# Expert gate-and-up product with the weights stationary, and a recurrent state kept as two heads above two heads

## The diff under test

In the expert loop VectorE copies the tile's gate and up weights to a fixed place (WT, two turns), which lies where the routing's TIH was. TensorE multiplies with blocks of WT stationary and the tokens moving, so the result comes out transposed, and H times SiLU is written straight to HT. The transposes of H, their copy and one stage of the pipeline are gone.

In the mixer the state ST8 and SE are 128 x 256: heads 0 and 1 on partitions 0 to 63, heads 2 and 3 on partitions 64 to 127. The output's part is two products of 64 rows, the new state two products of 64 columns into the right half of bank 2, which the G product uses too, with new waits for that.

```diff
-        TIH = sb("TIH", [P, NT, MT], stack=moe)
+        WT = sb("WT", [P, 2, KT, 2 * F], stack=moe)
+        TIH = WT[:, :, :, :].rearrange("p a k f -> p (a k f)")[:, 0:NT * MT].rearrange("p (t m) -> p t m", t=NT)
...
-        ST8 = sb("ST8", [P, DI], stack=mam)
-        SE = sb("SE", [P, DI], stack=mam)
+        ST8 = sb("ST8", [P, DI // 2], stack=mam)
+        SE = sb("SE", [P, DI // 2], stack=mam)
+        SMH = sb("SMH", [P, TB, SH // 2], stack=mam)
...
                 def decay_state(b, c):
                     pool.wait_ge(st_done, b * TB + c + 1)
-                    pool.tensor_tensor(by_head(SE[:, :]), by_head(ST8[:, :]), heads(1, c), ALU.mult).then_inc(se_done, 1)
+                    pool.tensor_tensor(SE[:, :].rearrange("p (h c) -> p h c", h=SH // 2), ST8[:, :].rearrange("p (h c) -> p h c", h=SH // 2),
+                                       SMH[:, c, :].unsqueeze(2).to_broadcast([P, SH // 2, SP_DIM]), ALU.mult).then_inc(se_done, 1)
...
-                for t, u in steps(pe, MT, 3, 8):
+                for t, u in steps(pe, MT, 2, 8):
...
                     if live(t - 1, MT):
                         v = (u - 1) % 2
-                        e = pe.value_load(EID[0:1, ds(t - 1, 1)], min_val=0, max_val=NE - 1)
                         pe.wait_ge(xrT_out, i - 1 + 3)
                         pe.wait_ge(h_done, i - 1 + 1)
-                        for kt in range(KT):
-                            mm = pe.matmul(ps[:, 2 + v, :], XRT[:, v, kt, :], WGU[:, ds(e, 1), kt, :].rearrange("p a f -> p (a f)"),
-                                           start=(kt == 0), stop=(kt == KT - 1))
+                        pe.wait_ge(wt_done, i - 1 + 1)
+                        for m in range(2 * FT):
+                            for kt in range(KT):
+                                mm = pe.matmul(ps[:, 2 + v, m * P:(m + 1) * P],
+                                               WT[:, v, kt, m * P:(m + 1) * P],
+                                               XRT[:, v, kt, :], start=(kt == 0), stop=(kt == KT - 1))
                         mm.then_inc(gu_ready, 1)
                     if live(t - 2, MT):
                         v = (u - 2) % 2
+                        e = pe.value_load(EID[0:1, ds(t - 2, 1)], min_val=0, max_val=NE - 1)
                         pe.wait_ge(h_done, i - 2 + 3)
-                        pe.wait_ge(hT_out, i - 2 + 1)
-                        for ft in range(FT):
-                            mm = pe.transpose(ps[:, 4 + v, ft * P:(ft + 1) * P], H[:, v, ft * P:(ft + 1) * P], ident[:, :])
-                        mm.then_inc(hT_ready, 1)
-                    if live(t - 3, MT):
-                        v = (u - 3) % 2
-                        e = pe.value_load(EID[0:1, ds(t - 3, 1)], min_val=0, max_val=NE - 1)
-                        pe.wait_ge(hT_out, i - 3 + 3)
-                        pe.wait_ge(y_out, i - 3 + 1)
+                        pe.wait_ge(y_out, i - 2 + 1)
...
                     pe.wait_ge(gm_done, t + 1)
+                    if c >= 2:
+                        pe.wait_ge(st_done, t)
                     pe.matmul(ps[:, 2, 0:P], XC[:, SH, tok], CZ[:, tok], start=True, stop=True).then_inc(g_ready, 1)
...
-                    pe.matmul(ps[:, 4, :], CZ[:, c * P:(c + 1) * P], ST8[:, :], start=True, stop=True).then_inc(yoff_ready, 1)
-                    pe.matmul(ps[:, 5, :], BCT[:, c % 2, :], XDEC[:, c % 2, :], start=True, stop=True).then_inc(st_ready, 1)
+                    tok = slice(c * P, (c + 1) * P)
+                    pe.matmul(ps[:, 4, DI // 2:DI], CZ[0:SN, tok], ST8[0:SN, :], start=True, stop=True)
+                    pe.matmul(ps[:, 5, 0:DI // 2], XC[SN:P, SH, tok], ST8[SN:P, :], start=True, stop=True).then_inc(yoff_ready, 1)
+                    if c < TB - 1:
+                        pe.wait_ge(gm_done, t + 3)
+                    for g in range(2):
+                        mm = pe.matmul(ps[g * SN:(g + 1) * SN, 2, DI // 2:DI], BCT[:, c % 2, 0:SN],
+                                       XDEC[:, c % 2, g * DI // 2:(g + 1) * DI // 2], start=True, stop=True)
+                    mm.then_inc(st_ready, 1)
...
-                for t, u in steps(dve, MT, 2, 4):
+                dve.wait_ge(w_arena, 16 * NE * (n + 1))
+                dve.wait_ge(route, n * ROUTE_STEPS + ROUTE_STEPS)
+                for t, u in steps(dve, MT, 1, 4):
                     i = n * MT + t
+                    if live(t, MT):
+                        e = dve.value_load(EID[0:1, ds(t, 1)], min_val=0, max_val=NE - 1)
+                        dve.wait_ge(gu_ready, i + 1)
+                        dve.tensor_copy(WT[:, u % 2, :, :].rearrange("p k f -> p (k f)"),
+                                        WGU[:, ds(e, 1), :, :].rearrange("p a k f -> p (a k f)")).then_inc(wt_done, 1)
                     if live(t - 1, MT):
                         v = (u - 1) % 2
                         dve.wait_ge(sgr_done, i - 1 + 1)
-                        dve.wait_ge(hT_ready, i - 1 + 1)
-                        dve.tensor_tensor(H[:, v, :], ps[:, 2 + v, F:2 * F], SGR[:, v, :], ALU.mult).then_inc(h_done, 1)
-                    if live(t - 2, MT):
-                        v = (u - 2) % 2
-                        dve.wait_ge(hT_ready, i - 2 + 3)
-                        dve.wait_ge(y_ready, i - 2 + 1)
-                        dve.tensor_copy(HT[:, v, :, :], ps[:, 4 + v, 0:FT * P].rearrange("p (k c) -> p k c", k=FT)).then_inc(hT_out, 1)
+                        dve.wait_ge(y_ready, i - 1 + 1)
+                        dve.tensor_tensor(HT[:, v, :, :], ps[:, 2 + v, F:2 * F].rearrange("p (k c) -> p k c", k=FT),
+                                          SGR[:, v, :].rearrange("p (k c) -> p k c", k=FT), ALU.mult).then_inc(h_done, 1)
...
-                    dve.tensor_tensor(ST8[:, :], ps[:, 5, :], SE[:, :], ALU.add).then_inc(st_done, 1)
+                    dve.tensor_tensor(ST8[:, :], ps[:, 2, DI // 2:DI], SE[:, :], ALU.add).then_inc(st_done, 1)
```

More of the change, by code:

```diff
@@ L315, in build @@
         SGR = sb("SGR", [P, 2, F], stack=moe)
-        H = sb("H", [P, 2, F], stack=moe)
         HT = sb("HT", [P, 2, FT, P], stack=moe)
@@ L399, in build @@
         xrT_ready, xrT_out, gu_ready, sgr_done = sem("xrT_ready"), sem("xrT_out"), sem("gu_ready"), sem("sgr_done")
-        h_done, hT_ready, hT_out = sem("h_done"), sem("hT_ready"), sem("hT_out")
+        h_done, wt_done = sem("h_done"), sem("wt_done")
         y_ready, y_out = sem("y_ready"), sem("y_out")
@@ L586, in _ @@
             pool.sem_inc(ctx_out, 1)
-            for two in (silu_done, hs_done, sh_added, xrT_out, gu_ready, h_done, hT_ready, hT_out, y_ready, y_out,
+            for two in (silu_done, hs_done, sh_added, xrT_out, gu_ready, h_done, y_ready, y_out,
                         conv_out, z_out, em_ready, em_out, yd_ready, st_ready, gT_ready, o_ready, sv_done, o_added):
@@ L774, in mix_batch @@
                 def mix_batch(b):
-                    pool.wait_ge(staged, (b + 1) * 4)
+                    pool.wait_ge(staged, (b + 1) * 5)
                     for s in range(TB + 1):
@@ L916, in mixture @@
                             act.activation(xs, xs, ACT.Copy, scale=SRS[:, row:row + 1]).then_inc(xs_done_act, 1)
-                for t, u in steps(act, MT, 3, 4):
+                for t, u in steps(act, MT, 2, 4):
                     i = n * MT + t
@@ L929, in mixture @@
                         act.activation(SGR[:, v, :], ps[:, 2 + v, 0:F], ACT.Silu).then_inc(sgr_done, 1)
-                    if live(t - 3, MT):
-                        v = (u - 3) % 4
-                        act.wait_ge(y_ready, i - 3 + 3)
-                        act.wait_ge(ys_free, i - 3 + 1)
+                    if live(t - 2, MT):
+                        v = (u - 2) % 4
+                        act.wait_ge(y_ready, i - 2 + 3)
+                        act.wait_ge(ys_free, i - 2 + 1)
                         act.activation(YS[:, v, :], ps[:, 6 + v % 2, 0:D], ACT.Copy).then_inc(y_out, 1)
@@ L1522, in mamba @@
                     pe.wait_ge(mxb_ready, b * 16 + 16)
+                    pe.wait_ge(st_done, b * TB + 1)
                     for c in range(TB):
@@ L1995, in stage @@
                 def stage(b):
-                    for a, src in enumerate((EX[:, 0, ds(b * TB, TB), :], EX[:, 1, ds(b * TB, TB), :],
-                                             WDEC[:, ds(b * TB, TB), :], DT[:, ds(b * TB, TB), :])):
+                    for a, src in ((0, EX[:, 0, ds(b * TB, TB), :]), (2, WDEC[:, ds(b * TB, TB), :]), (3, DT[:, ds(b * TB, TB), :])):
                         dve.tensor_tensor(SM[:, a, :, :], src, zeros[:, 0:TB * SH].rearrange("p (c h) -> p c h", h=SH),
+                                          ALU.add).then_inc(staged, 1)
+                    for g in range(2):
+                        rows, two = slice(g * SN, (g + 1) * SN), slice(g * SH // 2, (g + 1) * SH // 2)
+                        dve.tensor_tensor(SMH[rows, :, :], EX[rows, 1, ds(b * TB, TB), two],
```

(6 more changed lines are left out.)

## The program it belongs to

```python
# experts, used twice: 8 experts, each token goes to one, D = F = 256
h = jax.nn.silu(xe @ gate_w[e]) * (xe @ up_w[e])
out = out + jnp.where(m, h @ down_w[e], 0.0)
...
# Mamba mixer: 4 heads of 128 channels, state of 64 per channel, B and C shared by the heads
Y_diag = jnp.einsum('bclhn,bcshn,bhcls,bcshp->bclhp', C, B, Lmat, X)
states = jnp.einsum('bclhn,bhcl,bclhp->bchpn', B, decay_states, X)
new_states = jnp.einsum('bhzc,bchpn->bzhpn', decay_chunk, states)
Y_off = jnp.einsum('bclhn,bchpn,bhcl->bclhp', C, states, state_decay_out)
Y = (Y_diag + Y_off).reshape(b, L, h, p)
```

## The kernel as it stood

| | |
|---|---|
| time, median of 3 runs | 1854.1 us (1852.08 to 1857.54) |
| profiled execution | 1854.72 us, span 1853.0 us |
| TensorE, VectorE, ScalarE, GpSimd busy | 1754.3, 1243.8, 938.1, 516.2 us |
| 1100 to 1150 us (expert loop, 50 us): TensorE, VectorE, ScalarE, GpSimd busy | 50.00, 12.15, 17.72, 32.30 us |
| 1350 to 1400 us (mostly Mamba chunks, 50 us): the same | 47.93, 39.62, 27.69, 16.18 us |
| GpSimd per tile, mean ns: gather L702, scatter L707 | 971, 986 |
| VectorE per tile, mean ns: H product L1869, HT copy L1874 | 425, 415 |
| VectorE, 128x1024 f32 input, bf16 output, mean ns: ROWHOT L1819 | 1220 |
| VectorE per chunk, mean ns: GM L2014, MTM L2018, MTM L2022 (four) | 289, 739, 4 x 415 |
| VectorE per chunk, mean ns: T L2029, Y L2034, ST L2037, X L2044 | 688, 692, 685, 484 |
| GpSimd per chunk, mean ns: XDEC L739, SE L744, G L750 | 1120, 1051, 1268 |

### Its profile

The page is one execution under the profiler, slowest core; times in us unless marked ns, Lnnn a source line. Parts: engine busy times, 40 slices in busy tenths (PEclk is TensorE's granted clock), DMA queues, the critical chain, the costliest instruction groups (busy, mean ns, idle before and its releaser), DMA issues.

```text
span 1853.0 us, 25602 instructions
## 1 busy us (share of the span) xinstructions
PE 1754.3 (95%) x8030; PEld 812.1 (44%) x8031; DVE 1243.8 (67%) x2448; ACT 938.1 (51%) x1848; POOL 516.2 (28%) x602
## 2 busy tenths in 40 slices
PE   4999999999999999999898999988999999989998
PEld 2123333333433333332274566544646474645665
DVE  2888887988788888887065322676686767763224
ACT  1057766777667776777732333245362626323331
POOL 2411110111111101110313365211516161734651
PEclk9589999999999999999999999998999999999999
DMA  5232223232232222220312322410000000043226
GB/s 107 35 58 33 45 26 49 36 57 36 35 51 26 42 35 35 36 36 10 103 54 114 97 88 82 134 40 23 1 29 1 28 0 23 0 172 99 88 79 199
DMA packets 63189, 103.76 MB, mean 56 GB/s; under 512 B 10737, under 2 KB 39538, under 8 KB 62834
## 3 DMA queue, kind: packets, MB, share of 16 engines
q1 hardware_dynamic: 53682, 80.24, 20.1%
q0 software_dynamic: 7680, 20.98, 3.7%
q10 hardware_dynamic: 1728, 1.27, 0.2%
HBM read 44.39 MB, written 23.07 MB: 36 GB/s over the span
## 4 chain that ended last, share of the span: by engine, by line
PE 79%; DVE 6%; POOL 5%; issue 4%; ACT 3%; DMA 1%; SPq 0%; POOLq 0%; DVEq 0%; ACTq 0%
PE ps L1134 14%; PE ps L1109 13%; PE ps L1122 12%; PE ps L1358 7%; PE ps L1374 3%; PE ps L1089 3%; PE ps L1447 3%; PE ps L1311 3%; PE ps L1437 3%; PE ps L1265 2%; PE ps L1270 2%; DVE MX L1607 2%; POOL G L750 2%; PE ps L1221 1%; PE ps L1430 1%
## 5 line engine op out<-in xcount | busy, mean ns | idle before, releaser
L843 ACT ACTIVATE PB<-ps 128x512 f32<-128x512 f32 x1024 | 544.4, 601 | 257.0 <-PE ps L1122 256.0
L1607 DVE TENSOR_REDUCE MX<-ps 128x1 f32<-128x512 f32 x1024 | 637.8, 682 | 34.1 <-PE ps L1109 29.1
L1109 PE MATMUL ps<-KS,QS 96*128 96x512 bf16 x1024 | 408.8, 401 | 1.8 <-DVE MX L1607 1.4
L1122 PE MATMUL ps<-QS,KS 99*128 99x512 bf16 x1024 | 346.0, 381 | 4.3 <-ACT PB L843 4.1
L1134 PE MATMUL ps<-PB,VQ 128*32 128x512 f32 x2048 | 275.7, 605 | 0.2
L1109 PEld LDWEIGHTS ps<-KS,QS 96*128 96x128 bf16 x1024 | 99.9, 98 | 327.8 <-DVE MX L1607 272.4
L1122 PEld LDWEIGHTS ps<-QS,KS 99*128 99x128 bf16 x1024 | 99.1, 98 | 133.3 <-ACT PB L843 67.5
L1869 DVE TENSOR_TENSOR H<-ps,SGR 128x256 f32<-128x256 f32 x80 | 34.0, 425 | 178.0 <-ACT SGR L929 178.0
L1358 PE MATMUL ps<-ARENA,XRT 128*128 x320 | 150.8, 593 | 0.7 <-ACT XRT L923 0.7
L621 POOL TENSOR_TENSOR HML<-R,zeros 128x512 bf16<-128x512 f32 x32 | 40.7, 1273 | 345.0 <-DVE R L1596 345.0
L629 POOL TENSOR_TENSOR VQ<-VS,zeros 128x512 f32<-128x512 f32 x16 | 20.3, 1271 | 308.3 <-PE ps L1134 254.2
(11 more groups left out here) (242 smaller groups left out, 2510.1 us busy)
## 6 DMA issues: line engine op xcount, KB each, us to landing
QS<-HML SPq DMA_DIRECT2D x96, 128.0 KB, 6.2
KS<-HML SPq DMA_DIRECT2D x96, 128.0 KB, 6.6
ARENA<-in_w_gu SPq DMA_DIRECT2D x16, 512.0 KB, 6.9
experts_x<-XS SPq DMA_DIRECT2D x16, 512.0 KB, 2.9
XS<-experts_y SPq DMA_DIRECT2D x16, 512.0 KB, 5.0
XIN<-in_x SPq DMA_DIRECT2D x16, 256.0 KB, 4.2
XB<-XNT SPq DMA_DIRECT2D x4, 1024.0 KB, 4.7
X<-in_x SPq DMA_DIRECT2D x4, 1024.0 KB, 10.1
```

The source lines that it names most:

```text
L843: act.activation(PB[:, ks % 2, m, :], ps[:, (step * QH + m) % SCORE_BANKS, :], ACT.Exp, scale=float(HD) ** -0.5).then_inc(exp_done, 1)
L1109: pe.matmul(ps[:, ROW_BANK + unit % ROW_BANKS, :], QS[0:ROWS, j, m, qt * P:(qt + 1) * P], KS[0:ROWS, j, m, kh * HALF:(kh + 1) * HALF], sta ...
L1122: pe.matmul(ps[:, n % SCORE_BANKS, :], KS[0:SROWS, j, m, kt * P:(kt + 1) * P], QS[0:SROWS, j, m, half * HALF:(half + 1) * HALF], start=Tru ...
L1607: dve.tensor_reduce(MX[:, n:n + 1], ps[:, ROW_BANK + (q * MAX_UNITS + n) % ROW_BANKS, :], AX.X, ALU.max).then_inc(max_taken, 1)
```

## On the chip

New time over old: 0.9878, so faster.

The changed kernel takes 1831.9 us (median of 4 runs, 1831.3 to 1832.7) against 1854.2 us for the kernel before: 22.3 us less, ratio 0.9878 with a 95% interval of 0.9861 to 0.9896, so 1.2% faster and clear of the noise. The profiled execution spans 1830.4 us.

The account below looks back on a forecast made before the run. TensorE was taken to set the pace of both loops, with VectorE next in the chunks at 5.2 us. The terms summed as 1854 - 13 - 2 - 10 = 1829, say 1830 us, range 1815 to 1848 us.

Parts of the forecast that it names:

- Expert tiles: Expert loop, 80 tiles: turned product 1.78 us instead of 1.72 us, H transposes gone; -0.16 us per tile, -13 us in all.
- The fear that the copy would hold GpSimd up: Expert loop: the weight copy keeps GpSimd from working while it runs, so a tile costs 3.18 us instead of 3.02 us.
- Ends of the expert loops: Tail of the expert loop: one pipeline stage fewer, about 1 us less per mixture, -2 us.
- Chunk turns: 32 Mamba chunks at 5.55 us: TensorE needs 4.69 us, VectorE limits at 5.2 us; about -0.3 us each, -10 us in all.
- a turn with only one overlapping pair: Mamba chunks: if only one of the two split state products overlaps, TensorE needs 5.12 us per chunk.
- The overlap of row halves: Mamba state products, 0.86 us each: they halve only if halves run together; shown for column groups, no row for row split.
- The new wait in bank 2: Mamba chunks: the state product's new wait for the next chunk's GM should be met early; no time charged.
- The strongest way to slower: Weight copy stops GpSimd in expert tiles and half arrays do not overlap: 1854 + 13 = 1867 us; chance of slower 0.07.

## Looking back

### Why the prediction was right

Forecast were 1830 us with a range of 1815 to 1848 us; measured were 1831.9 us against 1854.2 us. The mechanism held: TensorE has less to do in both loops. The amounts for the tiles and the chunks came out too, the second one by luck: its step named the wrong limit. A third term, the ends of the expert loops, had the wrong sign.

**The main cause.** TensorE sets the pace of the expert loops and of the chunk loop, and the change takes work from it in both: 0.15 us from each of 80 expert tiles and 0.36 us from each full chunk turn. The expert part alone brought the kernel from 1853.9 to 1842.0 us, the mixer part alone to 1843.2 us, and both to 1831.9 us: 11.8 + 10.7 = 22.5 us, where both gave 22.3 us. In the profiles the loops and the chunk stretches gave 10.9 + 9.8 = 20.7 us of it; where the rest lies is open.

**Expert tiles: right, 13 us forecast, 12 us measured.** The step was that eight products of 128 columns cost hardly more than two of 512, read from products of that size in the mixer, while the transposes go. In the trace the turned product takes 1.78 us as worked out, and the tile 2.87 instead of 3.02 us, without a gap. VectorE's copy of the weights (0.71 us) and GpSimd's gather (1.02 us) stay in TensorE's shadow. The Trainium skill, VectorE: DVE Perf Modes, "The perf-mode tier table", gives a float32 copy within SBUF twice the rate of a product of two tensors. The trace agrees: the copy takes 0.71 us for 1024 elements, and the product of two such tensors in the Mamba chunks 0.69 us for 512. The fear that the copy would hold GpSimd up for its whole length came down to 0.05 us per gather, though 72 of the 80 gathers ran beside a copy.

**Ends of the expert loops: wrong.** Two microseconds less were forecast from the shorter pipeline, and nothing was charged at its head. At the tail TensorE's idle time fell only from 0.57 to 0.15 us in the first loop and from 0.44 to 0.15 us in the second, 0.7 us in all; the work of the missing stage itself is already counted with the tiles. At the head the first product now waits for the first weight copy, which VectorE begins only after the sums of the shared expert. TensorE's timeline of the kernel after and VectorE's at the head of the first loop:

```profile
1044.13 0.69 DVE L1860 TENSOR_TENSOR X<-ps,X 128x512 f32<-128x512 f32 x1 [0.96 <-PE ps L1313]
...
1045.25 1.46 DVE L1877 COPY WT<-ARENA 128x1024 f32 x2 [0.42 <-issue]
...
1046.19 1.02 PE L1361 MATMUL ps<-XRT,WT 128*128 128x128 f32 x7 [1.66 <-DVE WT L1877]
```

The wait is 1.66 us, where it was 0.34 us for XRT (the transposed tokens), and 1.30 us in the second loop, where it was 0.34 us too. So the heads cost 2.3 us, the ends together cost 1.6 us instead of giving 2 us, and the loops gained 10.9 us instead of 15 us.

**Chunk turns: 10 us forecast, 9.8 us measured in the profile and 10.7 us in runs of that part alone, but by another limit than forecast.** The forecast was that overlapping halves would bring TensorE to 4.69 us per chunk and VectorE would then hold the turn at 5.2 us. The turn is 5.19 us, but TensorE sets it. With 0.4 us of work taken off VectorE the turn stayed at 5.19 us; with 0.87 us taken off TensorE the first full turn fell from 5.25 to 4.39 us and the next from 5.19 to 4.49 us. Two terms were mis-sized, and that both led to 5.2 us is luck. VectorE's work was put at 5 us by adding the mean durations of its instructions, but the four MTM products, 0.415 us each, overlap and take 1.14 us together, not 1.66 us; it waits 0.68 us per chunk for the projection. And a pair of halves doesn't cost half a product: 0.64 us on rows and 0.58 us on columns instead of 0.43 us each, with 0.09 and 0.05 us more on the products beside them: 0.5 us that the forecast of 4.69 us lacked. The forecast also put a turn with only one overlapping pair at 5.12 us on TensorE; with either pair one after the other it was 5.62 us, longer than before the change.

**The overlap of row halves: a guess that held.** Before the change only products on separate column groups were seen to overlap. In the changed kernel the row halves start 0.01 us apart, and when both were put on the same rows the pair took 1.06 instead of 0.64 us and the kernel 1843.8 us. The Trainium skill, TensorE: Matmul & The Clock Gate, "Packing small matmuls", says that products on different row groups run at once, a few nanoseconds apart; the trace agrees. The Trainium skill, TensorEngine Tiling (Array Packing), "Key Properties", says that a change of the tiling mode drains the engine. That fits the 0.09 us that the four full-size products ahead of the 64-row pair took more, also when its halves did not overlap; no run here takes that term apart further.

**The new wait in bank 2: not as harmless as forecast, but small.** The new state product goes to the bank from which VectorE makes GM (the G product with its mask). It was to find the next chunk's GM done, and it does in the full turns. Near the start of each sequence the other new wait shows instead: the G product of the third chunk waits 0.66 us for the state sum that reads the same bank. There a turn takes 6.58 instead of 6.21 us, which is one reason why each of the last three sequences gains 2.3 us and not 8 times 0.36 us = 2.9 us. The same wait stands close behind TensorE's work: with the 0.87 us taken off TensorE, the G product started 0.15 us after the state sum ended, in turn after turn.

**The strongest way to slower** (1867 us: the copy stops GpSimd and no halves overlap) missed on both conditions: a gather took 0.05 us more, and both pairs of halves overlap. Its price left out what halves cost one after the other. Even so, with the row halves one after the other and the rest as changed the kernel took 1843.8 us, against 1853.7 us before the change, in one run each.

### What to carry to other kernels

Where TensorE runs without a gap, count what holds it from start to start: in float32 eight products of 128 columns took 1.78 us and two of 512 took 1.72 us, so turning a product round was nearly free and it saved the transposes behind it. Split a product of half the rows or columns only if its halves sit on different groups, and charge a pair with about 0.6 us where one whole one took 0.86 us, and 0.05 to 0.09 us for its neighbours. Before calling another engine the next limit, look at its waits in one steady turn instead of adding mean durations, and look at the head of a loop for each new input that the loop needs.

### What the runs showed of the hardware that was not expected

- Halves one after the other are dearer than the whole: two 64-row products of 256 columns took 1.06 us and two 64-column ones 1.01 us, where one product of 512 columns took 0.86 us.
- Four full-size products ahead of a pair of 64-row ones held the engine 0.98 instead of 0.89 us, also where the pair did not overlap.
- VectorE's product of two tensors in SBUF (128 x 512) took 0.69 us, but 0.94, 1.14 and 1.15 us where it started while a GpSimd product of the same size had 0.40, 0.59 and 0.61 us to run. In the kernel before it took 1.06 us where 0.52 us were left.
- The start of the first expert loop moved between 1043.1 and 1046.8 us from kernel to kernel without any change ahead of it that would explain it; in the five profiles that started it latest (1045.1 us or more), the granted clock from 900 to 950 us and from 1010 to 1020 us had been 0.97 and 0.66, in the other three 1.00 and 0.83.
